# Graph layer on one core: the output computed transposed, with V's blocks as the stationary operand

## The chip, the cores and the metric

The kernel runs on one core of a Trainium2 chip. The metric is the device time of one execution in microseconds (us), as the median of several runs. TensorE, the matrix engine, is PE in the profile, its weight loads are PEld; DVE is VectorE, ACT is ScalarE, POOL is GpSimd and SP is the engine that issues most DMAs.

## The reference

```python
h = jnp.maximum(_layernorm(x, axis=-1), 0.0)
x = x + _L0_gnn_ref(h, adj, L0_gnn_x, L0_gnn_weight, L0_gnn_bias)
# with
support = jnp.concatenate((adj @ input, adj, x), axis=1)
return support @ weight + bias
```

Here x and the layer's own x (xg below) are 4096 x 256, adj is 4096 x 4096, and the weight has 256 + 4096 + 256 rows of 256, called w1, w2, w3. Both kernels use that the sum is out = x + adj @ V + xg @ w3 + bias, with V = h @ w1 + w2 (4096 x 256), so adj is read once and multiplied once.

## The kernel before

Every factor is split into a high part (rounded to the matrix engine's fp32r type) and a low part (the rest), and a product is the sum of three: high times high, high times V's low, low times V's high. ScalarE writes the high part (`split_high`, L270: aH from raw), VectorE subtracts for the low part (`split_low`, L348: aL).

V has 32 blocks of 128 rows; each block lies in SBUF as [high | low], 512 columns. The output is made in 8 groups of 512 rows; a group is 4 tiles of 128 rows, each with a PSUM bank of its own that holds [V-high sum | V-low sum]. The groups take turns between banks 0 to 3 and 4 to 7. A group runs over 16 chunks of adj (512 rows x 256 columns, 512 KB, ring of 4 buffers), and first over xg's chunk.

In `products` the stationary operand (the second argument of a matmul, which is loaded into the array) is a 128 x 128 block of adj, and V is the moving one:

```python
nc.tensor.matmul(acc[:, bank], high, v, start=first, stop=False)
return nc.tensor.matmul(acc[:, bank, 0, :], low, v[:, 0, :], start=False, stop=last)
```

So each block of adj costs a pair: L454 moves 512 columns of V, L455 moves 256. A tile takes two pairs per chunk. There are 8 x 4 x (32 + 2) = 1088 pairs, 136 in a group. At the end of a group `evacuate` on VectorE adds the two halves of each bank and x (to which POOL has added the bias) in two operations per tile, L364 and L367, and a DMA stores it.

V is made while group 0 runs, in steps of two blocks: DVE takes mean and variance (L388, L431), ACT the root, DVE the reciprocal, POOL a Newton step for it, ACT normalises (L318), TensorE transposes (L485, 4 per step), ACT takes relu and the high part (L292), DVE the low part (L373), TensorE projects by w1 (`step`, L508 to L510, 12 matmuls of 256 columns per step), DVE adds w2 (L424), and ACT and DVE split V (L296, L409). The order on each engine is written out by hand in `steps` and `step`; `groups` then runs groups 1 to 7. Engines meet through semaphores. A loop of 9 x 2 products of the identity (L535) warms TensorE up.

Of the kernel before, what the change touches and what calls it, by code (L numbers as in the profile page):

```python
# [3 lines left out]

P = 128
N = 4096
F = 256
FC = F // P
KT = N // P
TPC = 2
CHUNKS = KT // TPC
TPG = 4  # L20
ROWS = TPG * P
GROUPS = N // ROWS
RING = 4
ITER = CHUNKS // RING
EPS = 1e-5
WARMUP = 9
assert ITER == TPG


def build(nc, x, adj, xg, w1, w2, w3, bias, out):  # L30
# [8 lines left out]
    ctx = ExitStack()  # L39
    with ctx:  # L40
# [6 lines left out]

        V = sb("V", [P, KT + FC, 2, F], f32r)
        X = sb("X", [P, KT, F])
        raw = sb("raw", [P, RING, TPC, ROWS])  # L50
        aH = sb("aH", [P, RING, TPC, ROWS], f32r)
        aL = sb("aL", [P, RING, TPC, ROWS], f32r)
        xgraw = sb("xgraw", [P, FC, ROWS])
        xgH = sb("xgH", [P, FC, ROWS], f32r)
        xgL = sb("xgL", [P, FC, ROWS], f32r)
        w2s = sb("w2s", [P, RING, TPC, F])
        w1raw = sb("w1raw", [P, FC, F])
        w3raw = sb("w3raw", [P, FC, F])
        w1H = sb("w1H", [P, FC, F], f32r)
        w1L = sb("w1L", [P, FC, F], f32r)  # L60
        bias_all = sb("bias_all", [P, F])
# [3 lines left out]
        bn = sb("bn", [P, 2, TPC, 6])  # L65
        mv = sb("mv", [P, 2, TPC, 2])
        sd = sb("sd", [P, 2, TPC])
        r0 = sb("r0", [P, 2, TPC])
        nwt = sb("nwt", [P, 2, 5, TPC])
        rstd = sb("rstd", [P, 2, TPC])  # L70
        nmr = sb("nmr", [P, 2, TPC])
        xn = sb("xn", [P, 2, TPC, F])
        hH = sb("hH", [P, 2, FC, TPC * P], f32r)
        hL = sb("hL", [P, 2, FC, TPC * P], f32r)
        vf = sb("vf", [P, 2, TPC, F])
        outs = sb("outs", [P, TPG, F])

        acc = ctx.enter_context(nc.psum_tensor("acc", [P, 2 * TPG, 2, F], f32))
        hT = [acc[:, 4 + b, :, :] for b in range(2)]
        vP = [acc[:, 6 + b, :, :] for b in range(2)]


        w1_loaded, w3_loaded = sem("w1_loaded"), sem("w3_loaded")
        bias_loaded = sem("bias_loaded")
        x_first = [sem(f"x_first{i}") for i in range(RING)]
        x_loaded = [sem(f"x_loaded{i}") for i in range(RING)]
        w2_loaded = [sem(f"w2_loaded{i}") for i in range(RING)]  # L90
        adj_loaded = [sem(f"adj_loaded{i}") for i in range(RING)]
        xg_loaded = sem("xg_loaded")
        ident_zero, ident_ready = sem("ident_zero"), sem("ident_ready")
        warmed = sem("warmed")
# [3 lines left out]
        xn_ready, hT_ready = sem("xn_ready"), sem("hT_ready")  # L98
        hH_ready, h_ready = sem("hH_ready"), sem("h_ready")
        vP_ready, vf_ready = sem("vP_ready"), sem("vf_ready")  # L100
        vH_ready, v_ready = sem("vH_ready"), sem("v_ready")
        w1H_ready, w1_ready = sem("w1H_ready"), sem("w1_ready")
        w3H_ready, w3_ready = sem("w3H_ready"), sem("w3_ready")
        xgH_ready, xg_ready, xg_used = sem("xgH_ready"), sem("xg_ready"), sem("xg_used")
        aH_ready, a_ready = sem("aH_ready"), sem("a_ready")


        tile_summed = sem("tile_summed")
        biased, half_added, evacuated = sem("biased"), sem("half_added"), sem("evacuated")
        out_stored, tail_stored = sem("out_stored"), sem("tail_stored")  # L110
# [3 lines left out]
        def inside(i, last):  # L114

            return not isinstance(i, int) or 0 <= i < last

        def later(i, first):

            return not isinstance(i, int) or i >= first  # L120

        def early(i):

            return isinstance(i, int) and i < 0

        def at(i, step):
            return isinstance(i, int) and i == step

        def chunk_load(n, slot):

            return (n + (RING - slot)) * (16 // RING)

        LEAD = 4

        def steps(eng, step):
            for t in range(-LEAD, 0):
                step(t, t % RING)
            with eng.Fori(0, ITER - 1) as i:  # L140
                for u in range(RING):
                    step(i * RING + u, u)
            for t in range(CHUNKS - RING, CHUNKS):
                step(t, t % RING)


        def groups(eng, group):
            group(1, 1)
            with eng.Fori(0, (GROUPS - 2) // 2) as pair:
                group(pair * 2 + 2, 0)  # L150
                group(pair * 2 + 3, 1)

        @block.sync
        def _(sp):
            def load_adj(g, c, slot):
                sp.dma_start(raw[:, slot], adj[g, c]).then_inc(adj_loaded[slot], 16)

            def load_w2(s, slot):
                sp.dma_start(w2s[:, slot], w2[:, bass.ds(s * TPC, TPC), :]).then_inc(w2_loaded[slot], 16)


            def load_first_x(s):
                sp.dma_start(X[:, s * TPC:(s + 1) * TPC, :], x[:, s * TPC:(s + 1) * TPC, :]).then_inc(x_first[s], 16)  # L163

            load_first_x(0)
            sp.dma_start(w3raw[:], w3).then_inc(w3_loaded, 16)
            sp.dma_start(xgraw[:], xg[0]).then_inc(xg_loaded, 16)
            load_first_x(1)
            sp.dma_start(w1raw[:], w1).then_inc(w1_loaded, 16)
            load_adj(0, 0, 0)  # L170
            load_w2(0, 0)
            load_first_x(2)
            load_adj(0, 1, 1)
            load_w2(1, 1)
            load_first_x(3)
            for s in range(2, RING):
                load_adj(0, s, s)
                load_w2(s, s)
            sp.dma_start(bias_all[:], bias.to_broadcast([P, F])).then_inc(bias_loaded, 16)
            with sp.Fori(1, ITER) as i:  # L180
                for u in range(RING):
                    c = i * RING + u

                    sp.wait_ge(vf_ready, c - (RING - 1))
                    load_w2(c, u)
                    sp.wait_ge(a_ready, c - (RING - 1))
                    load_adj(0, c, u)
            with sp.Fori(1, GROUPS) as g:
                sp.wait_ge(xg_ready, g)
                sp.dma_start(xgraw[:], xg[g]).then_inc(xg_loaded, 16)  # L190
                with sp.Fori(0, ITER) as i:
                    for u in range(RING):
                        sp.wait_ge(a_ready, g * CHUNKS + i * RING + (u - (RING - 1)))
                        load_adj(g, i * RING + u, u)
# [7 lines left out]
        def _(pool):  # L202
# [5 lines left out]
            def step(t, u):  # L208
                s = t + LEAD
                b = u % 2  # L210
                if not inside(s, CHUNKS):
                    return
# [4 lines left out]
                if later(s, 2):  # L217
                    pool.wait_ge(xn_ready, s - 1)
# [345 lines left out]
```

## Time and profile before

| | before |
|---|---|
| median of 3 runs | 433.6 us |
| the runs | 432.65 to 434.7 us |
| profiled execution, its own time (span) | 432.6 us |
| TensorE busy, mean granted clock | 98% of the span, 0.995 |
| VectorE, ScalarE, GpSimd busy | 56%, 42%, 17% |
| weight loads busy | 86% |
| DMA | 84.69 MB, mean 196 GB/s |

The profiled execution is given by its span; nothing else of it lies around the span in the record. A matmul's shown duration holds its latency too, and overlaps the next; how long it holds the engine is the distance from its start to the next one's.

### The profile page before, as it was taken

The numbers are of one execution on the slowest core, as the hardware profiler recorded it, in microseconds if no ns is written. First come the engines' busy times: TensorE is split into PE (matmuls) and PEld (weight loads), VectorE is DVE, ScalarE is ACT, GpSimd is POOL, SyncE is SP. The second block draws the span as 40 slices with busy tenths as digits, with TensorE's granted clock in tenths as the row PEclk, the third lists the DMA queues.
The fourth block names the chain that finished last, engine by engine and source line by source line (L and its number), as shares of the span: only waits on it lengthen the run. The fifth ranks groups of instructions, "written<-read, shape, count | busy, mean of one in ns | idle before, by whom it ended". The sixth has DMA issues, their size and how long they took to land.

```text
span 432.6 us, 7813 instructions
## 1 busy us (share of the span) xinstructions
PE 422.4 (98%) x2468; PEld 370.1 (86%) x2468; DVE 240.7 (56%) x331; ACT 183.0 (42%) x220; POOL 72.2 (17%) x185
## 2 busy tenths in 40 slices
PE   5999999999999999999999999999999999999996
PEld 5889999988888888888888888888888888888885
DVE  3888888773456444544446355644556344645442
ACT  4767677453334233423344233423343233423320
POOL 2354453400004000220004000310004000400002
PEclk9899999999999999999999999999999999999999
DMA  7966656364576456664566356644477356645502
GB/s 267 372 216 248 221 201 237 99 197 167 177 235 239 150 188 200 238 199 146 194 217 236 135 190 223 242 165 158 182 240 239 139 181 223 234 149 194 181 13 98
DMA packets 25451, 84.69 MB, mean 196 GB/s; under 512 B 2912, under 2 KB 3552, under 8 KB 25440
## 3 DMA queue, kind: packets, MB, share of 16 engines
q1 hardware_dynamic: 23472, 77.74, 52.2%
q0 software_dynamic: 1968, 6.82, 4.3%
q8 instruction: 6, 0.10, 0.1%
q14 instruction: 5, 0.04, 0.0%
HBM read 80.35 MB, written 4.19 MB: 195 GB/s over the span
## 4 chain that ended last, share of the span: by engine, by line
PE 94%; DMA 1%; DVE 1%; issue 1%; POOL 1%; ACT 1%; SPq 0%; DVEq 0%; ACTq 0%; POOLq 0%
PE acc L454 58%; PE acc L455 29%; PE acc L508 2%; PE acc L485 2%; PE acc L509 2%; PE acc L510 2%; DMA w1raw<-w 1%; DVE outs L364 0%; ACT xn L318 0%; POOL rstd L229 0%; SPq L163 0%; DVE outs L367 0%; DVE bn L388 0%; ACT w1H L286 0%; POOL nwt L227 0%
## 5 line engine op out<-in xcount | busy, mean ns | idle before, releaser
L454 PE MATMUL acc<-V,aH 128*128 (+1 forms) x1024 | 364.3, 400 | 0.0
L455 PE MATMUL acc<-V,aL 128*128 (+1 forms) x1024 | 287.5, 281 | 0.0
L348 DVE TENSOR_TENSOR aL<-raw,aH 128x1024 fp32r<-128x1024 f32 x128 | 159.4, 1246 | 159.3 <-ACT aH L270 159.3
L454 PEld LDWEIGHTS acc<-V,aH 128*128 128x128 f32 x1024 | 192.4, 188 | 46.6
L270 ACT ACTIVATE aH<-raw 128x1024 fp32r<-128x1024 f32 x128 | 135.4, 1060 | 205.9 <-PE acc L455 205.9
L455 PEld LDWEIGHTS acc<-V,aL 128*128 128x128 f32 x1024 | 193.5, 189 | 0.0
L257 POOL DMA_DIRECT2D out<-outs x7 | 4.0, 565 | 305.2 <-DVE outs L367 305.2
L254 POOL TENSOR_TENSOR X<-X,bias_all 128x256 f32 x28 | 31.2, 1142 | 1.8 <-ACT xn L318 1.6
L454 PE MATMUL acc<-V,xgH 128*128 128x512 f32 x64 | 23.9, 410 | 0.0
L318 ACT ACTIVATE xn<-X,nmr,rstd 128x256 f32 (+1 forms) x32 | 17.4, 591 | 3.9 <-POOL nmr L231 3.5
L508 PE MATMUL acc<-w1H,hH 128*128 128x256 f32 x64 | 18.6, 290 | 0.0
L509 PE MATMUL acc<-w1L,hH 128*128 128x256 f32 x64 | 18.4, 288 | 0.0
L455 PE MATMUL acc<-V,xgL 128*128 128x256 f32 x64 | 18.4, 287 | 0.0
L510 PE MATMUL acc<-w1H,hL 128*128 128x256 f32 x64 | 18.2, 285 | 0.0
L364 DVE TENSOR_TENSOR outs<-acc,X (+1 forms) x32 | 13.4, 418 | 6.2 <-PE acc L455 6.1
L367 DVE TENSOR_TENSOR outs<-acc,outs (+1 forms) x32 | 13.6, 425 | 4.0
L292 ACT ACTIVATE hH<-acc 128x512 fp32r<-128x512 f32 x16 | 9.5, 596 | 13.9 <-PE acc L485 13.8
L454 PEld LDWEIGHTS acc<-V,xgH 128*128 128x128 f32 x64 | 12.3, 192 | 3.0
L373 DVE SCALAR_TENSOR_TENSOR hL<-acc,hH 128x512 fp32r<-128x512 f32 x16 | 11.0, 691 | 5.8 <-ACT hH L292 5.8
L485 PE MATMUL acc<-ident,xn 128*128 128x128 f32 x64 | 9.7, 275 | 4.6 <-ACT xn L318 4.6
L424 DVE TENSOR_TENSOR vf<-acc,w2s 128x512 f32<-128x512 f32 x16 | 11.1, 692 | 4.6 <-issue 3.5
L508 PEld LDWEIGHTS acc<-w1H,hH 128*128 128x128 f32 x64 | 12.4, 194 | 1.1 <-DVE hL L373 0.3
(37 smaller groups left out, 162.3 us busy)
## 6 DMA issues: line engine op xcount, KB each, us to landing
raw<-adj SPq DMA_DIRECT2D x128, 512.0 KB, 3.3
xgraw<-xg SPq DMA_DIRECT2D x8, 512.0 KB, 4.5
w2s<-w SPq DMA_DIRECT2D x16, 256.0 KB, 2.6
out<-outs POOLq DMA_DIRECT2D x7, 512.0 KB, 4.5
X<-x POOLq DMA_DIRECT2D x12, 256.0 KB, 2.9
X<-x SPq DMA_DIRECT2D x4, 256.0 KB, 6.8
out<-outs SPq DMA_DIRECT2D x4, 128.0 KB, 1.9
w3raw<-w SPq DMA_DIRECT2D x1, 256.0 KB, 3.0
```

The lines of the kernel that those rows point to most:

```text
L254: nc.gpsimd.tensor_tensor(tile, tile, bias_all[:].rearrange("p (a f) -> p a f", a=1), ALU.add).then_inc(biased, 1)
L270: nc.scalar.activation(aH[:, slot], raw[:, slot], ACT.Copy).then_inc(aH_ready, 1)
L318: last = nc.scalar.activation(xn[:, b, k, :], X[:, bass.ds(s * TPC + k, 1), :], ACT.Identity, bias=nmr[:, b, k:k + 1], scale=rstd[:, b, k: ...
L348: nc.vector.tensor_tensor(aL[:, slot], raw[:, slot], aH[:, slot].bitcast(f32), ALU.subtract)\
L364: nc.vector.tensor_tensor(o, acc[:, bass.ds(par * TPG + j, 1), 1, :], tile, ALU.add)\
L367: nc.vector.tensor_tensor(o, acc[:, bass.ds(par * TPG + j, 1), 0, :], o, ALU.add)\
L454: nc.tensor.matmul(acc[:, bank], high, v, start=first, stop=False)
L455: return nc.tensor.matmul(acc[:, bank, 0, :], low, v[:, 0, :], start=False, stop=last)
L485: last = nc.tensor.transpose(hT[b][:, f, k * P:(k + 1) * P], xn[:, b, k, f * P:(f + 1) * P], ident[:])
L508: nc.tensor.matmul(vP[b][:, k], h_high, w1H[:, f, :], start=f == 0, stop=False)
L509: nc.tensor.matmul(vP[b][:, k], h_high, w1L[:, f, :], start=False, stop=False)
L510: last = nc.tensor.matmul(vP[b][:, k], h_low, w1H[:, f, :], start=False, stop=f == FC - 1)
```

## The change

The same three products are summed, but the output is made transposed: the 256 output features lie on the partitions (two halves, nh) and 512 output rows along the bank. The stationary operand is now a 128 x 128 block of V (high or low), and the moving one is 512 rows of adj's high or low part (`sum_half`). A pass makes 1024 output rows (g = 0, 1) with 4 banks; 4 passes alternate between banks 0 to 3 and 4 to 7. A chunk is 256 columns of adj for 1024 rows (1 MB); its two k-blocks (kh) are column blocks of adj that lie 2048 apart, so V is stored and computed in that order. Within `sum_half` four matmuls in a row have the same V-high block as stationary (aH for g = 0 and 1, then aL for g = 0 and 1), then two have V-low; g changes each time, and with it the bank. The last chunk of a pass (`sum_last`) goes bank by bank instead.

Around it: aH and aL have rings of 3 buffers of 1 MB in place of 4 of 512 KB, raw stays at 4 (of 1 MB each). A bank now holds a finished sum, so evacuation is one operation of 512 columns per bank, with the bias as a per-partition scalar and x loaded transposed ahead into `res`. The normalisation's scale is left out in front of relu and applied behind the projection (`v_full`, where VectorE multiplies by rstd and adds w2), so that VectorE only subtracts the mean (`centre`) and ScalarE's normalising step is gone. w1 and w3 are loaded from ScalarE's queue. All loops are written out, and the warm-up is 14 products in place of 18. The host prepares and undoes the layouts.

```diff
-GROUPS = N // ROWS
-RING = 4
+G = 512
+PAIRS = N // (2 * P)
+STEPS = PAIRS + 1
+PASSES = N // (2 * G)
+CHUNKS = PASSES * STEPS
+RAW = 4
+HL = 3
+XRING = 4
-WARMUP = 9
+WARMUP = 14
+HALF = 2
...
+            load_x(0)
+            sp.dma_start(raw[:, 0, 0:HALF], xg[0, :, 0:HALF]).then_inc(xg_half_loaded, 16)
+            load_w2(0)
+            load_x(1)
+            sp.dma_start(raw[:, 0, HALF:], xg[0, :, HALF:]).then_inc(raw_loaded[0], 16)
+            load_chunk(1)
+            load_x(2)
+            load_w2(1)
+            load_chunk(2)
+            load_x(3)
+            load_w2(2)
+            load_chunk(3)
+            load_w2(3)
...
+            act.dma_start(w1raw[:], w1).then_inc(w1_loaded, 16)
+            act.dma_start(w3raw[:], w3).then_inc(w3_loaded, 16)
...
+            h_high(0)
+            xg_high(0)
+            deviation(1)
+            xg_high(1)
+            v_high(0)
+            h_high(1)
+            a_high(1)
...
-            def evacuate(e, par, j):
-
-                tile = X[:, bass.ds(e * TPG + j, 1), :]
-                o = outs[:, bass.ds(j, 1), :]
-                if later(e, 1):
-                    dve.wait_ge(out_stored, e * 16)
-                dve.wait_ge(biased, e * TPG + j + 1)
-
-                dve.wait_ge(tile_summed, e * (CHUNKS * TPG) + ((RING + CHUNKS - 1) * TPG + 1) + j)
-                nc.vector.tensor_tensor(o, acc[:, bass.ds(par * TPG + j, 1), 1, :], tile, ALU.add)\
-                    .then_inc(half_added, 1)
-                dve.wait_ge(half_added, e * TPG + j + 1)
-                nc.vector.tensor_tensor(o, acc[:, bass.ds(par * TPG + j, 1), 0, :], o, ALU.add)\
-                    .then_inc(evacuated, 1)
...
+                    last = nc.vector.tensor_scalar(xc[:, b, k], X[:, s % XRING, k], mv[:, b, k, 0:1], None,
+                                                   ALU.subtract)
+                last.then_inc(xc_ready, 1)
...
+                    last = nc.vector.scalar_tensor_tensor(out=vf[:, b, k], in0=vP[b][:, k], scalar=rstd[:, b, k:k + 1],
+                                                          in1=w2s[:, s % XRING, k], op0=ALU.mult, op1=ALU.add)
+                last.then_inc(vf_ready, 1)
...
+                    nc.vector.scalar_tensor_tensor(out=res[:, p % 2, j], in0=acc[:, (p % 2) * 4 + j],
+                                                   scalar=bias_s[:, j % 2:j % 2 + 1], in1=res[:, p % 2, j],
+                                                   op0=ALU.add, op1=ALU.add).then_inc(evacuated, 1)
...
-            def products(bank, high, low, v, first, last):
-
-                nc.tensor.matmul(acc[:, bank], high, v, start=first, stop=False)
-                return nc.tensor.matmul(acc[:, bank, 0, :], low, v[:, 0, :], start=False, stop=last)
...
-            def sum_tiles(c, slot, par, tiles):
-
-                for j in tiles:
-                    rows = slice(j * P, (j + 1) * P)
-                    for k in range(TPC):
-                        v = V[:, bass.ds(c * TPC + k, 1), :, :].rearrange("p a h f -> p (a h) f")
-                        last = products(par * TPG + j, aH[:, slot, k, rows], aL[:, slot, k, rows], v, False,
-                                        at(c, CHUNKS - 1) and k == TPC - 1)
-                    last.then_inc(tile_summed, 1)
...
+            def sum_half(c, kh):
+                pe.wait_ge(aL_ready, 2 * c + kh + 1)
+                i, first = pair_of(c), c % STEPS == 0 and kh == 0
+                bank = [[(pass_of(c) % 2) * 4 + g * 2 + nh for nh in range(2)] for g in range(2)]
+                for nh in range(2):
+                    n = slice(nh * P, nh * P + P)
+                    for g in range(2):
+                        nc.tensor.matmul(acc[:, bank[g][nh]], V[:, kh, i, 0, n], aH[:, c % HL, 2 * kh + g],
+                                         start=first, stop=False)
+                    for g in range(2):
+                        nc.tensor.matmul(acc[:, bank[g][nh]], V[:, kh, i, 0, n], aL[:, c % HL, 2 * kh + g],
+                                         start=False, stop=False)
+                    for g in range(2):
+                        last = nc.tensor.matmul(acc[:, bank[g][nh]], V[:, kh, i, 1, n], aH[:, c % HL, 2 * kh + g],
+                                                start=False, stop=False)
+                if kh == 1:
+                    last.then_inc(summed, 4)
+
+            def sum_last(c):
+
+                pe.wait_ge(aL_ready, 2 * c + 2)
+                for g in range(2):
+                    for nh in range(2):
+                        bank = (pass_of(c) % 2) * 4 + g * 2 + nh
+                        product(c, bank, 0, nh, g, False, False)
+                        product(c, bank, 1, nh, 2 + g, False, True).then_inc(summed, 1)
...
+            transpose(0)
+            project(0)
+            pe.wait_ge(w3L_ready, 1)
+            sum_half(0, 0)
+            transpose(1)
+            project(1)
+            sum_half(0, 1)
+            for t in range(PAIRS):
+                if t + 2 < PAIRS:
+                    transpose(t + 2)
+                pe.wait_ge(vL_ready, t + 1)
+                if t < PAIRS - 1:
+                    sum_half(t + 1, 0)
+                if t + 2 < PAIRS:
+                    project(t + 2)
+                if t < PAIRS - 1:
+                    sum_half(t + 1, 1)
+                else:
+                    sum_last(t + 1)
```

TensorE's queue in the middle of a group, before (a row is one instruction; the names are out<-moving,stationary; `L517` and ISA rows advance an address). The first lines are the end of a chunk:

```order
L455 MATMUL acc<-V,aL 128x256
L454 MATMUL acc<-V,aH 128x512
L455 MATMUL acc<-V,aL 128x256
L517 REGISTER_ALU
L454 ISA
L454 MATMUL acc<-V,aH 128x512
L455 MATMUL acc<-V,aL 128x256
L454 ISA
L454 MATMUL acc<-V,aH 128x512
```

And the same engine in the middle of a pass after the change, one half chunk, 12 matmuls:

```order
L394 MATMUL acc<-aH,V 128x512 x2
L397 MATMUL acc<-aL,V 128x512 x2
L400 MATMUL acc<-aH,V 128x512 x2
L394 MATMUL acc<-aH,V 128x512 x2
L397 MATMUL acc<-aL,V 128x512 x2
L400 MATMUL acc<-aH,V 128x512 x2
```

Pairs of 512 and 256 columns, with a block of adj loaded for each matmul, became runs of 512 columns with V's blocks loaded: 24 matmuls where the same work took 32.

VectorE's queue at the start, before, from xg's low part to the first chunk's low part:

```order
L353 TENSOR_TENSOR xgL<-xgraw,xgH 128x1024
L388 BN_STATS bn<-X 128x6 x2
L431 BN_AGGR mv<-bn 128x2 x2
L401 TENSOR_TENSOR w1L<-w1raw,w1H 128x512
L436 RECIPROCAL r<-sd 128x2
L373 SCALAR_TENSOR_TENSOR hL<-acc,hH 128x512
L388 BN_STATS bn<-X 128x6 x2
L431 BN_AGGR mv<-bn 128x2 x2
L348 TENSOR_TENSOR aL<-raw,aH 128x1024
```

And after, from w3's low part to the second hL (xc is x less its mean; each L269 row is half of xg's chunk):

```order
L337 TENSOR_TENSOR V<-w3raw,V 128x2x256
L300 SCALAR_TENSOR_TENSOR hL<-acc,hH 128x512
L269 TENSOR_TENSOR aL<-raw,aH 128x1024
L275 BN_STATS bn<-X 128x6 x2
L284 BN_AGGR mv<-bn 128x2 x2
L290 TENSOR_SCALAR xc<-X,mv 128x256 x2
L296 RECIPROCAL r<-sd 128x2
L312 SCALAR_TENSOR_TENSOR vf<-acc,rstd,w2s 128x256 x2
L269 TENSOR_TENSOR aL<-raw,aH 128x1024
L318 TENSOR_TENSOR V<-vf,V 128x2x256
L300 SCALAR_TENSOR_TENSOR hL<-acc,hH 128x512
```

The low part of the first h (hL) moved ahead of xg's low part and waits for no scaling; the next h's low part stands behind both halves of xg, v_full and V's low part.

## Rows read from the trace of the kernel before

**Rows 1.** The page, part 1: busy time of each engine, share of span.

```profile
PE 422.4 (98%) x2468; PEld 370.1 (86%) x2468; DVE 240.7 (56%) x331; ACT 183.0 (42%) x220; POOL 72.2 (17%) x185
```

**Rows 2.** The chain of waits, TensorE: us in total, times, longest us.

```profile
PE acc L485 <- ACT xn L318: 4.6, 3, 3.2
```

**Rows 3.** Windows: us, busy of PE, PEld, DVE, ACT, POOL, PEclk, DMA share, GB/s.

```profile
11.80:15.20 3.40, 3.40 (x16) 3.10 (x15) 2.71 (x6) 2.85 (x6) 1.95 (x9) 0.50 1.04 403
92.30:428.50 336.20, 336.20 (x1905) 291.49 (x1904) 166.68 (x176) 121.41 (x115) 35.13 (x35) 1.00 0.55 189
```

**Rows 4.** Timeline, TensorE, groups 1 to 7: first and last matmul.

```profile
92.26 0.40 PE L454 MATMUL acc<-V,xgH 128*128 128x512 f32 x1
...
428.52 0.28 PE L455 MATMUL acc<-V,aL 128*128 128x256 f32 x1
```

**Rows 5.** Timeline, TensorE, one projection and the matmul behind it.

```profile
32.89 0.28 PE L508 MATMUL acc<-w1H,hH 128*128 128x256 f32 x1
33.01 0.28 PE L509 MATMUL acc<-w1L,hH 128*128 128x256 f32 x1
33.12 0.28 PE L510 MATMUL acc<-w1H,hL 128*128 128x256 f32 x1
...
34.33 0.39 PE L454 MATMUL acc<-V,aH 128*128 x1
```

**Rows 6.** Timeline, TensorE, first products at the lower clock.

```profile
12.20 0.63 PE L454 MATMUL acc<-V,xgH 128*128 128x512 f32 x1
12.63 0.41 PE L455 MATMUL acc<-V,xgL 128*128 128x256 f32 x1
```

**Rows 7.** Timeline, TensorE, group 3, consecutive.

```profile
200.03 0.40 PE L454 MATMUL acc<-V,aH 128*128 x1
200.26 0.28 PE L455 MATMUL acc<-V,aL 128*128 x1
200.38 0.40 PE L454 MATMUL acc<-V,aH 128*128 x1
```

**Rows 8.** Weight load of the projection's second matmul, grouped by line and form.

```profile
L509 PEld LDWEIGHTS acc<-w1L,hH 128*128 128x128 f32 x64 | 12.4, 194 | 0.0
```

**Rows 9.** Timeline, TensorE, chunk 3: transposes in front of a product pair.

```profile
30.34 0.60 PE L485 MATMUL acc<-ident,xn 128*128 128x128 f32 x4
...
31.02 0.28 PE L455 MATMUL acc<-V,aL 128*128 x1
```

**Rows 10.** Timeline of the start: warm-up, first transposes, first moments.

```profile
1.85 5.74 PE L535 MATMUL acc<-ident 128*128 128x128 f32 x36 [1.85 <-POOL ident L205]
10.82 0.66 PE L485 MATMUL acc<-ident,xn 128*128 128x128 f32 x4 [3.23 <-ACT xn L318]
4.38 0.25 DVE L431 BATCH_NORM_AGGREGATE mv<-bn 128x2 f32<-128x6 f32 x2
```

**Rows 11.** Other engines' work, grouped by line and form: busy us, mean ns.

```profile
L348 DVE TENSOR_TENSOR aL<-raw,aH 128x1024 fp32r<-128x1024 f32 x128 | 159.4, 1246 | 159.3 <-ACT aH L270 159.3
L270 ACT ACTIVATE aH<-raw 128x1024 fp32r<-128x1024 f32 x128 | 135.4, 1060 | 205.9 <-PE acc L455 205.9
L364 DVE TENSOR_TENSOR outs<-acc,X x28 | 11.7, 418 | 0.0
L373 DVE SCALAR_TENSOR_TENSOR hL<-acc,hH 128x512 fp32r<-128x512 f32 x16 | 11.0, 691 | 5.8 <-ACT hH L292 5.8
L292 ACT ACTIVATE hH<-acc 128x512 fp32r<-128x512 f32 x16 | 9.5, 596 | 13.9 <-PE acc L485 13.8
L388 DVE BATCH_NORM_STATS2 bn<-X 128x6 f32 x24 | 8.9, 411 | 0.0
```

**Rows 12.** The end: last VectorE row; the page's DMA issues with landing times.

```profile
429.88 0.43 DVE L367 TENSOR_TENSOR outs<-acc,outs 128x256 f32<-128x256 f32 x1
raw<-adj SPq DMA_DIRECT2D x128, 512.0 KB, 3.3
out<-outs SPq DMA_DIRECT2D x4, 128.0 KB, 1.9
```

More of the change, by code:

```diff
@@ L118, in later @@
[L118 to L144, printed above, removed]
@@ L147, in groups @@
[L147 to L151, printed above, removed]
+        vH_ready, vL_ready = sem("vH_ready"), sem("vL_ready")
+        w1H_ready, w1L_ready = sem("w1H_ready"), sem("w1L_ready")
+        w3H_ready, w3L_ready = sem("w3H_ready"), sem("w3L_ready")
+        aH_ready, aL_ready, summed = sem("aH_ready"), sem("aL_ready"), sem("summed")
+        evacuated = sem("evacuated")
@@ L188, in _ @@
[L188 to L194, printed above, removed]
-            for j in range(TPG):
-                sp.wait_ge(evacuated, (GROUPS - 1) * TPG + j + 1)
-                sp.dma_start(out[GROUPS - 1, :, j, :], outs[:, j, :]).then_inc(tail_stored, 16)
@@ L206, in _ @@
                                     pattern=[[-1, P]], channel_multiplier=1).then_inc(ident_ready, 1)
[L208 to L212, printed above, removed]
-                var, mean = mv[:, b, :, 1], mv[:, b, :, 0]
-                half, r15, negmean, sq, cube = (nwt[:, b, k, :] for k in range(5))
-                r = r0[:, b]
+            pool.dma_start(bias_s[:], bias).then_inc(bias_loaded, 16)
@@ L259, in _, with load_res @@
[L259 to L262 removed]
+                pool.wait_ge(newton, s * 5 + 5)
+                nc.gpsimd.tensor_tensor(rstd[:, b], cube, r15, ALU.add).then_inc(rstd_ready, 1)
+            def load_res(p):
+                pool.dma_start(res[:, p % 2], xt[p]).then_inc(res_loaded[p % 2], 16)
@@ new lines, in _ @@
+            invert(1)
+            v_full(0)
+            xg_low(1)
+            v_low(0)
+            h_low(1)
+            moments(2)
+            centre(2)
+            a_low(1)
+            v_full(1)
+            invert(2)
+            moments(3)
+            centre(3)
+            invert(3)
+            for t in range(PAIRS):
+                if t + 4 < PAIRS:
+                    moments(t + 4)
+                if t + 2 < PAIRS:
+                    h_low(t + 2)
+                if t + 1 < PAIRS:
+                    v_low(t + 1)
+                if t + 4 < PAIRS:
+                    centre(t + 4)
+                a_low(t + 2)
+                if t + 2 < PAIRS:
+                    v_full(t + 2)
+                if t + 4 < PAIRS:
+                    invert(t + 4)
@@ L532, in _, with product @@
-            pe.wait_ge(ident_ready, 1)
-            with pe.Fori(0, WARMUP):
-                for b in range(2):
-                    nc.tensor.matmul(vP[b][:, 0, 0:P], ident[:], ident[:], start=True, stop=True)
-            steps(pe, step)
-            groups(pe, group)
+            def product(c, bank, kh, nh, block, first, last):
+                i = pair_of(c)
+                n = slice(nh * P, nh * P + P)
+                high, low = aH[:, c % HL, block], aL[:, c % HL, block]
+                nc.tensor.matmul(acc[:, bank], V[:, kh, i, 0, n], high, start=first, stop=False)
+                nc.tensor.matmul(acc[:, bank], V[:, kh, i, 1, n], high, start=False, stop=False)
+                return nc.tensor.matmul(acc[:, bank], V[:, kh, i, 0, n], low, start=False, stop=last)
@@ L540 @@
+            for c in range(STEPS, CHUNKS):
+                if c % STEPS == 0 and pass_of(c) >= 2:
+                    pe.wait_ge(evacuated, 4 * (pass_of(c) - 1))
+                if c % STEPS == STEPS - 1:
+                    sum_last(c)
+                else:
+                    sum_half(c, 0)
+                    sum_half(c, 1)
 def kernel(x, adj, L0_gnn_x, L0_gnn_weight, L0_gnn_bias):
```

577 lines of the change are left out of this document (245 added, 332 removed).

## The prediction

> **What bounds the kernel now.** I read the page's busy line first: TensorE is busy 98% of the span [rows 1]. Then the waits of TensorE, which all lie in the first 26 us: 4.6 us for the normalised x, 3.2 of it at once [rows 2]. From group 1 on it never waits, and its clock is granted in full [rows 3]. So the time is a sum over TensorE's instructions plus a start and a tail, and the question is what one instruction costs. The shown durations overlap, so I take distances between starts.
>
> Groups 1 to 7 run from 92.26 us to the start of the last matmul at 428.52 [rows 4]; with 0.12 for that one this is 336.4 us for 7 x 136 = 952 pairs, 353.3 ns a pair of 512 + 256 columns. Every pair is alike in the timeline, whether it stays in its bank or enters the next. Two further prices: a projection's 12 matmuls of 256 columns take 34.33 - 32.89 = 1.44 us, 120 ns each [rows 5]; four transposes in front of a product add 31.02 - 30.34 - 0.24 = 0.44 us [rows 9].
>
> The sum for before: 1088 pairs x 353.3 = 384.4; 192 projection matmuls x 120 = 23.0; 16 sets of transposes x 0.44 = 7.0; together 414.4. The first transposes start at 10.82 [rows 10]. The stream ends at 428.64, so waits and slow clock behind 10.82 cost 428.64 - 10.82 - 414.4 = 3.4. Start and stalls together are 14.2. The tail from 428.64 to the end is 4.0. Total 432.6, the profiled execution's time; the median of the runs is 433.6, 1.0 more.
>
> **The matmuls.** Columns streamed stay the same: 1088 x 768 = 1632 x 512 = 835,584. What changes is how they are cut: 1632 matmuls of 512 where there were 1088 of 512 and 1088 of 256. The price f of a 512 followed by a 512 has no row. Three readings of it:
>
> - The pair less a 256 at the projection's price: 353.3 - 120 = 233.3 ns.
> - The direct distance from L454's start to L455's, 0.23 here, the rest of the pair to the next L454 being 0.12 [rows 7]; starts are rounded to 0.01, which leaves room up to 236.
> - If the surcharge is proportional to columns, twice the projection's: 240. If it is the same for each matmul, however long: at the lower clock 512 columns took 12.63 - 12.20 = 0.43 [rows 6] with the clock at 0.50 [rows 3], so at the full clock pure streaming is 0.213 for 512 and 0.107 for 256; the pair holds 33 above that, 16.7 a matmul, and f = 230. The floor is 213.
>
> I take 233.3: both prices in it are measured at the full clock. The main sum becomes 1632 x 233.3 = 380.8, less by **3.6 us**. One ns of f is 1.63 us.
>
> I give nothing for the shared stationary block. In the projection L508 and L509 already have the same stationary in a row, and L509 is still preceded by a weight load of its own, 194 ns [rows 8]; the steps at 32.89, 33.01 and 33.12 are as long as all others [rows 5]. A load that is issued anyway runs beside the matmul before it, and a 512 gives it more cover than a 256. I give nothing for the bank that changes either: before, the bank changes at every second pair, and such pairs cost what the others do. What no row shows is a 512 followed by another bank.
>
> The Trainium skill, "TensorE: Matmul & The Clock Gate", section "Back-to-back issue gap", puts a warm matmul at its columns over 2.4 GHz plus 2.5 ns. For the pair of before that is 325 ns; the trace has 353.3 and does not agree. What it would make of the change is the second rival below.
>
> Projection and transposes keep their numbers: 192 and 64, 23.0 and 7.0.
>
> **The start.** The warm-up begins at 1.85; 36 records took 5.74 [rows 10], 28 take 28/36 of it, until 6.3. Mean and variance of the first x are there at 4.38 + 0.25 = 4.63 [rows 10]. Before, the transposes then wait for root, Newton step and normalising, until 10.82. After, VectorE only subtracts the mean: two operations of 128 x 256. That tensor_scalar has no row; the nearest, a tensor_tensor of this size, is 0.42 [rows 11], so ready at 5.5. The first transposes start when the warm-up ends, at 6.3. Then, with 0.60 for relu, 0.69 for each 512-wide VectorE operation, 1.06 and 1.25 for the halves of xg (as L270 and L348, 128 x 1024), 0.82 for the moments and 0.84 for centring or v_full [rows 11]:
>
> - transposes end 6.7; relu 7.3; hL 8.0; projection 8.0 to 9.5 (stall 1.3);
> - xg's first half: ScalarE to 8.4, VectorE to 9.7; 12 products 9.7 to 12.5 (stall 0.2);
> - transposes of step 1 to 12.9. Its hL stands behind moments, centring, v_full, xg's second half and V's low part: 9.7 + 1.9 + 0.2 + 0.8 + 1.25 + 0.7 + 0.7 = 15.2; stall 2.2;
> - projection and 12 products to 19.4, transposes, 12 products to 22.7. Meanwhile VectorE does two more moments and centrings, v_full and the first full chunk's low part (2048 wide, 2 x 1.25 = 2.5 at most), then moments and hL of step 2: ready at 23.9; stall 1.2.
>
> Stalls 4.9, start and stalls 6.3 + 4.9 = 11.2 against 14.2: **-3.0 us**. From there a step of V takes TensorE 24 x 0.233 + 1.44 + 0.44 = 7.5 us and VectorE about 0.8 + 0.7 + 0.7 + 1.1 + 2.5 + 0.85 + 0.15 = 6.8, so VectorE catches up. It is 90% busy there; each further 0.1 us per step would be hidden up to 0.7. This stretch lasts 16 steps, 120 us, twice as long as before, with the same V to make. The loads: 1 MB per 5.6 us is the rate of before. x for step 4 is queued behind 3 MB of chunks; it has to be in by 22, and in the stretch of 11.80 to 15.20 the queues moved 403 GB/s [rows 3], by which the 6.75 MB ahead need 17 us from 2 us on. Tight; a miss costs 1 to 3 us.
>
> The clock: before, after 3.23 us without work it fell to 0.50 for a stretch of 3.4 us [rows 3]. After, the longest stall is 2.2. If it falls too, half of 3.4, 1.7 us, is lost. I do not charge it.
>
> **Rings and evacuation.** aH's buffer of chunk c is free when chunk c-3 is summed, 11.2 us ahead of its use; ScalarE and VectorE need at most 2 x 1.06 + 2 x 1.25 = 4.6 of these. At a pass's end VectorE does four evacuations of 0.69, 2.8 us, ahead of a low part that has some 6 us of slack. Hidden; without that cover it would be 2.8 for each of 3 passes.
>
> **The tail.** Before: last VectorE operation ends at 429.88 + 0.43, the end is 2.3 later, with 128 KB per DMA that land in 1.9 [rows 12]. After: one evacuation of 0.69 instead of 0.42 + 0.43 and what was queued, but 256 KB. Between 1.9 for 128 KB and 3.3 for 512 KB [rows 12] I take 2.5, 0.6 more. 0.2 + 0.1 + 0.7 + 2.9 = 3.9 against 4.0: nothing.
>
> **Sum.** 432.6 - 3.6 - 3.0 = 426.0; the median of before lies 1.0 above its profile, so 427.
>
> **Rivals.**
> - Slower: 512 after 512 costs 240 or more, because the surcharge goes with the columns and the 256 of the pair was the cheap one. 1632 x 240 = 391.7, total 436.9, median 438. For: two projections' 256 make 240. Against: the pair is 7 ns shorter than three 256s. It decides from f = 237.3 on (426.0 + 1.63 x 4.0 = 432.6). 12%.
> - The surcharge vanishes, by the change of bank or the shared block. Pure streaming is 213; with a few ns to spare, 216 gives 352.5, 28 less, total 398. For: a 512 has never been followed by another bank. Against: no other place shows a price for either. By the Trainium skill's formula above it would be this, 216. 13%; another 7% for part of it, 222 to 229.
> - VectorE does not keep up while V is made (x late, or its operations 10% longer beside the others): 16 steps that are 0.3 to 0.6 us longer, +5 to +10, total 431 to 437. 6%.
> - My forecast, f 230 to 237 and the start as worked out: 62%, 421 to 433.
>
> **Numbers.** Range: from f = 226 (415) to f = 238.5 (435), which leaves out most of the second rival and part of the first. The own range of the forecast is 421 to 433. A change of 0.5% (2.2 us) is about what measurement tells from none here. Faster by more than that means under 431.4: the second rival's 20 and most of the forecast's 62, together 0.72. Same: 0.15. Slower: 0.13.
>
> **What would show it.** In the profile after: starts of consecutive products 0.233 apart, whether the stationary is the same or not and whether the bank changes or not (`sum_last`, bank by bank, is the comparison); as many weight loads as matmuls; first transposes at 6.3, TensorE's waits near 5 us in all and before 25 us; a pass of 408 products 95.2 us; VectorE about 90% busy while V is made. Wrong if products are 0.216 or 0.240 apart, if weight loads are fewer, or if TensorE waits for aL or hL beyond 30 us.

## The result and the profile after

The changed kernel takes 418.6 us (median of 5 runs, 418.28 to 422.03) against 433.6: a ratio of 0.966, interval 0.963 to 0.970. It is 15.0 us faster, where 6.6 were forecast. The figure lies in the stated range (415 to 435), but below the forecast's own range of 421 to 433, and the gain is more than twice the forecast one: the direction and the place were right, two sizes were not.

The page of the profile after: part 1, the clock line of part 2, and three lines of part 5.

```profile
PE 410.5 (98%) x1916; PEld 343.3 (82%) x1916; DVE 225.6 (54%) x264; ACT 152.4 (36%) x121; POOL 24.7 (6%) x110
PEclk9799999999999999999999999999999999999999
...
L394 PE MATMUL acc<-aH,V 128*128 128x512 f32 x512 | 160.2, 394 | 0.0
L397 PE MATMUL acc<-aL,V 128*128 128x512 f32 x512 | 158.4, 391 | 0.0
L397 PEld LDWEIGHTS acc<-aL,V 128*128 128x128 f32 x512 | 96.4, 188 | 20.8
```

TensorE is still busy 98% of the span, as in [rows 1]. Its 2468 matmuls became 1916, and there are still as many weight loads as matmuls: four matmuls in a row share a block in the code, and each loads it again (L397 has 512 of 512, as L509 had in [rows 8]).

Passes 1 to 3 have no waits. The timeline gives the first of their 1224 products and the last:

```profile
138.94 0.62 PE L394 MATMUL acc<-aH,V 128*128 128x512 f32 x2
...
416.15 0.39 PE L385 MATMUL acc<-aL,V 128*128 128x512 f32 x1
```

(416.15 - 138.94) / 1223 = 226.7 ns from start to start, where the pair of [rows 4] took 353.3. The L383 to L385 rows are `sum_last`, bank by bank; a few of them, and the tail's last rows:

```profile
414.79 0.39 PE L385 MATMUL acc<-aL,V 128*128 128x512 f32 x1
...
415.02 0.39 PE L383 MATMUL acc<-aH,V 128*128 128x512 f32 x1
...
415.25 0.39 PE L384 MATMUL acc<-aH,V 128*128 128x512 f32 x1
...
415.47 0.39 PE L385 MATMUL acc<-aL,V 128*128 128x512 f32 x1
...
416.58 0.75 DVE L327 SCALAR_TENSOR_TENSOR res<-acc,bias_s,res 128x512 f32<-128x512 f32 x1 [0.61 <-PE acc L385]
```

Steps of 0.22 to 0.23 here too, with six matmuls in one bank. The start, from TensorE's timeline, ScalarE's, VectorE's, and the window in which the clock is low (columns as in [rows 3]):

```profile
1.53 5.60 PE L443 MATMUL acc<-ident 128*128 128x128 f32 x28 [1.53 <-POOL ident L155]
6.96 0.60 PE L421 MATMUL acc<-ident,xc 128*128 128x128 f32 x4
10.63 0.58 PE L435 MATMUL acc<-w1H,hH 128*128 128x256 f32 x1 [3.07 <-DVE hL L300]
...
19.55 0.39 PE L435 MATMUL acc<-w1H,hH 128*128 128x256 f32 x1 [1.41 <-DVE hL L300]
```

```profile
8.62 0.63 ACT L236 ACTIVATE V<-w3raw 128x512 fp32r<-128x512 f32 x1 [2.96 <-DMA w3raw<-w]
9.16 0.58 ACT L220 ACTIVATE hH<-acc 128x512 fp32r<-128x512 f32 x1
```

```profile
9.28 0.69 DVE L337 TENSOR_TENSOR V<-w3raw,V 128x512 fp32r<-128x512 f32 x1 [2.62 <-ACT V L236]
9.89 0.68 DVE L300 SCALAR_TENSOR_TENSOR hL<-acc,hH 128x512 fp32r<-128x512 f32 x1
```

```profile
9.60:16.40 6.80, 5.77 (x20) 5.09 (x21) 6.41 (x14) 2.95 (x5) 2.33 (x6) 0.50 1.02 417
```

w3's splitting stands ahead of the first relu on ScalarE and ahead of the first hL on VectorE, and w3 lands at 8.6 us. TensorE waits 3.07 us, then runs at half the clock (0.50 in the window) until 16.4. This profiled execution is the longest of the five (422.03, mean clock 0.991); the others have a span of 416.5 to 416.9 and a clock of 0.998 to 1.0.

The sum for the profiled execution: 1632 products x 226.67 = 369.9; projection 23.0; transposes 7.1; the stream ends at 416.38, so start and stalls are 416.4 - 400.0 = 16.4; tail 3.8. Total 420.2. In an execution whose clock stays up, start and stalls are 13.0 and the total is 416.8.

Not all of that lies in the start. While V is made, nothing waits, but a step is a little longer than its parts. Two steps' transposes, and the window 30 to 120 us (columns as in [rows 3]):

```profile
31.52 0.60 PE L421 MATMUL acc<-ident,xc 128*128 128x128 f32 x4
...
38.94 0.60 PE L421 MATMUL acc<-ident,xc 128*128 128x128 f32 x4
```

```profile
30.00:120.00 90.00, 90.00 (x486) 76.86 (x485) 70.63 (x141) 37.02 (x47) 14.50 (x74) 1.00 0.59 220
```

A step takes 7.42 us, where 24 x 0.2267 + 1.44 + 0.44 is 7.32. Over 16 steps this is some 1.6 us of the 13.0, by estimate.

### The profile page after: what moved, and what is told of

The parts are those of the page before. It is cut to its first block, busy times and chain, and to the rows that moved or that the text cites. A ratio compares the mean times of both kernels' runs of the same rounds, so it can differ in the third digit from the quotient of the medians.

```text
span 420.2 us, 4749 instructions
## 1 busy us (share of the span) xinstructions
PE 410.5 (98%) x1916; PEld 343.3 (82%) x1916; DVE 225.6 (54%) x264; ACT 152.4 (36%) x121; POOL 24.7 (6%) x110
## 4 chain that ended last, share of the span: by engine, by line
PE 95%; DMA 2%; DVE 2%; issue 1%; ACT 0%; ACTq 0%; DVEq 0%
PE acc L394 27%; PE acc L400 27%; PE acc L397 27%; PE acc L435 2%; PE acc L436 2%; PE acc L437 2%; DMA w3raw<-w 2%; PE acc L384 2%; PE acc L385 2%; PE acc L383 2%; PE acc L421 1%; DVE hL L300 0%; DVE bn L275 0%; DVE vf L312 0%; DVE res L327 0%
## 5 line engine op out<-in xcount | busy, mean ns | idle before, releaser
L263 DVE TENSOR_TENSOR aL<-raw,aH 128x2048 fp32r<-128x2048 f32 x67 | 153.5, 2292 | 153.5 <-ACT aH L206 153.5
L206 ACT ACTIVATE aH<-raw 128x2048 fp32r<-128x2048 f32 x67 | 128.2, 1914 | 174.7 <-PE acc L400 163.9
L394 PE MATMUL acc<-aH,V 128*128 128x512 f32 x512 | 160.2, 394 | 0.0
L397 PE MATMUL acc<-aL,V 128*128 128x512 f32 x512 | 158.4, 391 | 0.0
L400 PE MATMUL acc<-aH,V 128*128 128x512 f32 x512 | 158.3, 390 | 0.0
L397 PEld LDWEIGHTS acc<-aL,V 128*128 128x128 f32 x512 | 96.4, 188 | 20.8
L400 PEld LDWEIGHTS acc<-aH,V 128*128 128x128 f32 x512 | 96.4, 188 | 20.4
L394 PEld LDWEIGHTS acc<-aH,V 128*128 128x128 f32 x512 | 94.6, 189 | 17.9
L300 DVE SCALAR_TENSOR_TENSOR hL<-acc,hH 128x512 fp32r<-128x512 f32 x16 | 11.0, 690 | 19.1 <-ACT hH L220 19.1
L327 DVE SCALAR_TENSOR_TENSOR res<-acc,bias_s,res 128x512 f32<-128x512 f32 x16 | 11.2, 744 | 9.7 <-PE acc L385 9.7
L312 DVE SCALAR_TENSOR_TENSOR vf<-acc,rstd,w2s 128x256 f32<-128x256 f32 x32 | 13.9, 477 | 0.1
L275 DVE BATCH_NORM_STATS2 bn<-X 128x6 f32<-128x256 f32 x32 | 11.8, 410 | 3.4 <-DMA X<-xn 3.4
L436 PEld LDWEIGHTS acc<-w1L,hH 128*128 128x128 f32 x64 | 12.7, 198 | 0.6
L437 PEld LDWEIGHTS acc<-w1H,hL 128*128 128x128 f32 x64 | 12.7, 198 | 0.0
L383 PE MATMUL acc<-aH,V 128*128 128x512 f32 x32 | 12.4, 389 | 0.0
L384 PE MATMUL acc<-aH,V 128*128 128x512 f32 x32 | 12.4, 389 | 0.0
```

What stands on the lines that cost most here:

```text
L206: nc.scalar.activation(aH[:, c % HL], raw[:, c % RAW], ACT.Copy).then_inc(aH_ready, 2)
L263: nc.vector.tensor_tensor(aL[:, c % HL], raw[:, c % RAW], aH[:, c % HL].bitcast(f32), ALU.subtract)\
L275: last = nc.vector.bn_stats(bn[:, s % 2, k, :], X[:, s % XRING, k])
L312: last = nc.vector.scalar_tensor_tensor(out=vf[:, b, k], in0=vP[b][:, k], scalar=rstd[:, b, k:k + 1], in1=w2s[:, s % XRING, k], op0=ALU.mu ...
L383: nc.tensor.matmul(acc[:, bank], V[:, kh, i, 0, n], high, start=first, stop=False)
L384: nc.tensor.matmul(acc[:, bank], V[:, kh, i, 1, n], high, start=False, stop=False)
```

## The experiments

The kernel before measured 433.5 to 434.3 beside them. The two kernels with cut products, the one with all products 512 wide and the one with the narrow block ran once each, so their times have no interval; what is read from them are distances inside one profile. "A half chunk" is 12 products of 512 columns, or what they were cut into.

**Order of the products.** `sum_half` bank by bank:

```diff
-                for nh in range(2):
-                    ...
+                for g in range(2):
+                    for nh in range(2):
+                        last = product(c, bank[g][nh], kh, nh, 2 * kh + g, first, False)
```

> The changed kernel with the products of every half chunk issued bank by bank: three matmuls in a row go into one bank, and neighbours share a V block only in two of three. Theory A (only the width of the neighbours matters): distances between starts stay at 226.7 ns, time as the changed kernel, within 1 us. Rival B (the order with shared blocks and changing banks is what made 512 columns cheap): distances go back to about 233 ns, 1536 x 6.7 = 10 us more, about 429.

Measured: 418.7 (418.38 to 420.24), ratio 0.967 (0.964 to 0.969). The 1224 products of passes 1 to 3 are 226.7 ns apart. This order still shares V's block between two of three products; the all-512 kernel below, where no two in a row share a block, has 226.7 too. So neither the shared block nor the changing bank is worth anything; rival B is out.

**Width of the products.** Two kernels cut the products of the middle chunks, another pattern in each pass, with the same result:

```diff
+                    last = nc.tensor.matmul(acc[0:cols, bank, lo:hi], V[:, kh, i, h, nh * P:nh * P + cols],
+                                            part[:, c % HL, 2 * kh + g, lo:hi], start=False, stop=False)
```

> The changed kernel, its 15 middle chunks of passes 1 to 3 with 512-column matmuls cut narrower, work and output the same. Pass 1 goes 512, 256, 512, 256; pass 2 all 256; pass 3 384, 128. Theory A (a matmul streams at 0.443 ns per column, but the next start comes no sooner than 120 ns, the time of a weight load): per half chunk, pass 1 at least 8 x 346.7 = 2.77 us and, by the pair of the kernel before, 8 x 353.3 = 2.83; pass 2 24 x 120 = 2.88; pass 3 12 x (170 + 120) = 3.48. Rival C (cost goes with columns only, V as the moving operand was the dear part): every pass 12 x 226.7 = 2.72 us. Time about 31 us above the changed kernel by A, equal to it by C.

> As the run before, with pass 1 512, 256, 256; pass 2 all 128; pass 3 320, 192. Theory A: per half chunk 6 x 466.7 = 2.80 us; 48 x 120 = 5.76; 12 x (141.7 + 120) = 3.14; in all about 107 us more than the changed kernel. Rival C: 2.72 in each pass, no more time. If the alternation itself costs 6.7 ns at each turn from 256 to 512, pass 1 is 2.84.

Measured: 450.8 and 511.9 us. TensorE's timeline of the first, in pass 1, 2 and 3 (a merged row x8 holds eight matmuls and names the form of its first):

```profile
150.84 0.40 PE L430 MATMUL acc<-aL,V 128*128 128x512 f32 x1
151.08 0.28 PE L430 MATMUL acc<-aH,V 128*128 128x256 f32 x1
151.19 0.40 PE L430 MATMUL acc<-aL,V 128*128 128x512 f32 x1
...
250.14 1.12 PE L430 MATMUL acc<-aH,V 128*128 128x256 f32 x8
251.10 0.28 PE L430 MATMUL acc<-aL,V 128*128 128x256 f32 x1
...
349.82 1.02 PE L430 MATMUL acc<-aH,V 128*128 128x384 f32 x6
350.69 0.68 PE L430 MATMUL acc<-aL,V 128*128 128x384 f32 x3
```

and of the second, in pass 1 and 2:

```profile
150.19 1.09 PE L430 MATMUL acc<-aH,V 128*128 128x512 f32 x6
151.12 0.63 PE L430 MATMUL acc<-aL,V 128*128 128x512 f32 x3
...
249.99 1.06 PE L430 MATMUL acc<-aL,V 128*128 128x128 f32 x8
250.88 0.50 PE L430 MATMUL acc<-aH,V 128*128 128x128 f32 x3
```

A step from 150.84 to 151.19 is a pair; eight 256s take 0.96; eight 128s 0.89. Medians over the 30 half chunks of each pass, divided by what is in them:

| cut | half chunk, us | ns | less columns / 2.4 GHz |
|---|---|---|---|
| 512 (uncut) | 2.72 | 226.7 | 13.3 |
| 256 | 2.88 | 120.0 | 13.3 |
| 512, 256, 256 | 2.80 | 466.7 for three | 40.0, or 3 x 13.3 |
| 512, 256 | 2.83 | 353.7 for two | 33.7, or 2 x 13.3 + 7.1 |
| 384, 128 | 3.44 | 286.7 for two | 73.3 |
| 320, 192 | 3.10 | 258.6 for two | 45.3 |
| 128 | 5.36 | 111.7 | 58.3 |

So a matmul costs its columns plus 13.3 ns, not less than 111.7 ns, and strictly alternating 512 and 256 costs some 7 more for each pair. Rival C is out. Theory A had the shape right, but not its prices: the floor is 111.7, not 120 (so the second kernel took 93 us more than the changed one, not 107), and cost does not go with columns alone. The pass with 512, 256, 256 shows no extra at all (2.80, where 6.7 ns at each turn from 256 to 512 would have made 2.84). With 192 taken as 111.7, 320, 192 gives 146.7 + 111.7 = 258.4; 384, 128 gives 285.0. Both fit within 2 ns.

**Roles.** Blocks of adj stay stationary as before, but all products are 512 wide:

```diff
-                return nc.tensor.matmul(acc[:, bank, 0, :], low, v[:, 0, :], start=False, stop=last)
+                return nc.tensor.matmul(acc[:, bank], low, v, start=False, stop=last)
```

> The kernel before with L455 moved over both halves of V's block, so that all its product matmuls are 512 wide; it adds low times low, which the kernel before leaves out. Blocks of adj stay the stationary operand. Theory A: 2176 x 226.7 = 493.2 us for the products in place of 384.4, total 541. Rival C (V as moving operand is dearer, 233 to 236 whatever the neighbour): 2176 x 235 = 511, total 559.

Measured: 540.9. The timeline has the first and the last of the 1904 products of groups 1 to 7:

```profile
103.93 0.39 PE L454 MATMUL acc<-V,xgH 128*128 128x512 f32 x1
...
535.28 0.39 PE L455 MATMUL acc<-V,aL 128*128 128x512 f32 x1
```

431.35 / 1903 = 226.7 ns again. At 512 columns it makes no difference whether V or adj is stationary; the width of the products alone explains the distance.

**The pair's extra.** The kernel before with its products regrouped, by two and by eight:

```diff
...
+                    for k in range(TPC):
+                        nc.tensor.matmul(acc[:, par * TPG + j], aH[:, slot, k, rows], vs[k], start=False, stop=False)
+                    for k in range(TPC):
+                        last = nc.tensor.matmul(acc[:, par * TPG + j, 0, :], aL[:, slot, k, rows], vs[k][:, 0, :],
+                                                start=False, stop=at(c, CHUNKS - 1) and k == TPC - 1)
```

(For groups of eight, the loop over the tiles stands inside, once around each of the two.)

> The kernel before, with the two pairs of a tile in a chunk issued as 512, 512, 256, 256 instead of 512, 256, 512, 256; nothing else. The cuts gave N/2.4 + 13.3 ns for a matmul of N columns and 6.7 ns more for each pair of 512 and 256. Theory A (the 6.7 comes at each turn from one width to the other): half of the turns go, 544 x 6.7 = 3.6 us less, ratio 0.992; if two equal ones in a row already clear it, 7.3 less, 0.983. Rival D (the 6.7 belongs to having loads of adj blocks close together, whatever the order): no change.

> The kernel before with all 512-column matmuls of a chunk first (8, in the first group 6 and 2), then all its 256-column ones. If the extra 6.7 ns of a pair come at turns between widths: 346.7 + little per pair, 384.4 less 7.0 for all, so 426 to 427 against 433.6, ratio 0.984, and still 7.3 above the changed kernel's products, the fixed 13.3 ns of 544 more matmuls. If grouping by two had already given all: 0.989 again.

Measured: by two 429.3, ratio 0.989 (0.986 to 0.992); by eight 430.1, 0.993 (0.990 to 0.996). By two, a timeline row of two 512s and one of two 256s:

```profile
200.28 0.63 PE L474 MATMUL acc<-V,aH 128*128 x2
200.75 0.39 PE L476 MATMUL acc<-V,aL 128*128 x2
200.98 0.62 PE L474 MATMUL acc<-V,aH 128*128 x2
```

By eight:

```profile
201.79 2.00 PE L474 MATMUL acc<-V,aH 128*128 x8
203.63 1.11 PE L478 MATMUL acc<-V,aL 128*128 x8
204.58 1.78 PE L474 MATMUL acc<-V,aH 128*128 x7
```

Four matmuls in 0.70 make 0.35 a pair, over groups 1 to 7 348.3 ns; by eight it is 349.2. The order matters, so rival D is out. But "a fixed price at each turn" fell as well: half the turns leave a quarter of the extra 6.7, an eighth of the turns more than a third. The medians of the distances in the traces say where it sits. In the pairs of before, from a 512 to the 256 behind it are 236 ns and from the 256 to the next 512 are 118. By two, both 512s take 233, the 256s 115 and 119. By eight, the 256s take 113, 119 and then 120 each, and the 512s behind them 233, 236, 228, 233, 231, until the last three are back at 227. So next to 256s a 512 is dearer than among its own kind, and a 256 behind a 512 a little cheaper. What inside the engine does that stays open.

**The block's columns.** Middle chunks with a stationary block of 64 columns:

> The changed kernel, where in the 15 middle chunks of passes 1 to 3 the stationary block is only 64 columns wide; it leaves out half of the output features there. Pass 1 cuts every 512 into four of 128, pass 2 goes 512, 256, 512, 256, pass 3 stays at 512. Theory E (the floor of 111.7 ns and the 13.3 ns are time of the load, which goes with the block's columns): 128 wide falls to 67 ns or so, a half chunk of pass 1 to about 3.2 us from 5.36, and 512 below 226.7; total about 436. Rival F (both are fixed for each matmul): 5.36 us and 226.7 ns stay, total about 500.

Measured: 426.5 us. The edit is cols = 64 in the matmul shown for the cuts. Timeline in pass 1, 2 and 3:

```profile
169.81 0.82 PE L430 MATMUL acc<-aH,V 128*64 128x128 f32 x11
170.47 0.64 PE L430 MATMUL acc<-aL,V 128*64 128x128 f32 x8
...
300.21 0.39 PE L430 MATMUL acc<-aL,V 128*64 128x512 f32 x1
300.44 0.27 PE L430 MATMUL acc<-aH,V 128*64 128x256 f32 x1
300.55 0.39 PE L430 MATMUL acc<-aL,V 128*64 128x512 f32 x1
...
399.68 1.09 PE L430 MATMUL acc<-aH,V 128*64 128x512 f32 x4
400.60 0.61 PE L430 MATMUL acc<-aL,V 128*64 128x512 f32 x2
```

128 wide falls to 60.0 ns (half chunk 2.88 us), a pair to 340.0, but 512 stays, at 230.0. The weight load of these chunks, grouped by line and form:

```profile
L430 PEld LDWEIGHTS acc<-aH,V 128*64 128x64 f32 x1560 | 140.2, 134 | 34.0
```

A load is shown with 134 ns where one of 128 columns has 188: 54 less, and the floor fell by 51.7. So the floor of 111.7 is the load of the next block. The fixed cost of a 512 is not: it did not fall (13.3 became 16.7, which is unexplained). Theory E holds for the floor and fails for the 512's fixed part; hence the 426.5 us, where it expected 436. The alternation's extra goes with the block's columns at least in part: in pass 2 a 512 takes 228 by the median, no more than its 230 among 512s, where it took 236 against 226.7 with 128 columns. How the pair's fall of 13.3 divides between that and the fixed part of the 256 is not shown, as no pass had only 256s with the narrow block.

The Trainium skill, "TensorE: Matmul & The Clock Gate", section "LDWEIGHTS (loading the stationary operand)", gives the load as the block's columns over 1.2 GHz. By estimate that is 107 and 53 ns; the floors of 111.7 and 60.0 agree to within 7.

**The start.** Three edits, each on top of the last: w3 behind the first h (on ScalarE, shown here, and on VectorE); xg's second half ahead of the second projection; the third h ahead of the fourth moments, and the second full chunk's low part ahead of the fifth.

```diff
             deviation(0)
+            h_high(0)
             act.wait_ge(w3_loaded, 16)
             nc.scalar.activation(V[:, :, PAIRS, 0, :], w3raw[:], ACT.Copy).then_inc(w3H_ready, 1)
-            h_high(0)
...
             transpose(1)
+            sum_half(0, 1)
             project(1)
-            sum_half(0, 1)
...
             invert(2)
+            h_low(2)
             moments(3)
...
+            v_low(1)
+            a_low(2)
+            v_full(2)
+            moments(4)
```

> The changed kernel with w3's splitting moved behind the first h on ScalarE and VectorE, nothing else. If w3's late landing holds up the first hL: the first projection starts at about 8.8 us instead of 9.7 to 10.6, the wait before it is about 1.4 us in every run, the clock does not fall behind it; 0.7 us less in most runs, about 417.9, and none near 422. If the first products wait for w3 and xg anyway: no change in the median.

> The same, and TensorE takes the second half of xg's products before the second projection instead of after it. The 1.4 us in which it waited for the second hL are then filled with 12 products: 1.4 us less than the run with w3 behind h, about 416.5. If VectorE's backlog sets the start instead (its low part of the first full chunk comes at 23 us), the wait turns up at the next step and less than 0.5 is gained.

> The run with the start reordered (w3 behind h, xg's second half ahead of the second projection), and VectorE and ScalarE now take the third h ahead of the fourth step's moments and centring, and the low part of chunk 2 ahead of the fifth step's. If VectorE's order of work is what holds TensorE in the first 24 us: the wait of 1.2 us before the third projection goes, 1.2 to 1.8 us less than the changed kernel, about 417.0. If its sheer amount holds it: the wait turns up before the second full chunk's low part, and the time is that of the reordered start, 418.3.

> The changed kernel once more, as the reference of the next run on the same chip: 418.6 in most runs, and about 3.4 more in a run where the clock falls behind the wait for the first hL.

Measured: w3 behind h 419.0 (418.71 to 419.13), reordered 418.3 (417.98 to 418.94), h first 418.5 (418.31 to 418.58), the changed kernel again 418.9 (418.32 to 421.07). Ratios 0.965, 0.964, 0.965, 0.967, with intervals that overlap: none of the three is faster than the changed kernel by more than the measurement tells. TensorE's waits (us in total, times, longest), first the changed kernel again, then h first, with the window 10 to 30 us of each:

```profile
PE acc L435 <- DVE hL L300: 4.3, 2, 2.9
...
10.00:30.00 20.00, 18.52 (x103) 15.54 (x103) 19.09 (x46) 9.05 (x14) 6.81 (x25) 1.00 0.97 389
```

```profile
PE acc L443 <- DVE hL L301: 2.1, 2, 1.4
...
PE acc L402 <- DVE aL L270: 1.2, 1, 1.2
PE acc L402 <- DVE aL L264: 0.4, 1, 0.4
...
10.00:30.00 20.00, 18.32 (x95) 15.34 (x96) 18.21 (x43) 8.63 (x13) 5.08 (x19) 1.00 0.98 391
```

The wait for hL shrinks from 4.3 to 2.1, and waits for aL take its place. The first of them is for xg's low part, without which no product can start. VectorE's timeline has it in the changed kernel again and with w3 behind h (in h first it starts at 9.86), and from h first the second full chunk's low part:

```profile
9.89 1.23 DVE L269 TENSOR_TENSOR aL<-raw,aH 128x1024 fp32r<-128x1024 f32 x1
...
10.02 1.23 DVE L269 TENSOR_TENSOR aL<-raw,aH 128x1024 fp32r<-128x1024 f32 x1 [0.17 <-ACT aH L214]
...
25.01 2.29 DVE L264 TENSOR_TENSOR aL<-raw,aH 128x2048 fp32r<-128x2048 f32 x1 [1.15 <-ACT aH L206]
```

Moving w3 behind h brings hL forward, but not xg's low part: ScalarE still splits w3, once it has landed, ahead of xg, and the first products need both. So the second branch of that run's expectation held, and no gain in the median is what it says. Whether the amount of work or its order sets the rest is open. For the amount speaks that in the changed kernel VectorE is busy 19.1 of 20 us, the queues 0.97, and that the second full chunk's low part starts at 25.1, 25.0 and 25.0 us in the changed kernel, the reordered start and h first. Against it, in h first VectorE is busy only 18.2 and stands idle 1.15 us in front of that low part, until ScalarE has its high part. No run loaded w3 earlier or took work away.

With w3 ahead of h (the changed kernel, bank by bank, and again), 4 of 15 runs lie above 420; behind it, none of 13. That may be the order's doing, but four high runs spread over 28 by chance would all fall in the first 15 one time in 15. That the clock's fall behind the wait of 3.07 us makes a run high is seen in one profile (422.03, clock 0.991). The other three have mean clocks of 0.995 and 0.996 and lie 1.6 to 2.5 us above the median of the first runs, not the 3.4 expected; no profile shows them. In the profile of the changed kernel again the wait was 2.87 us, and the granted clock stayed at 1.00.

## Why the prediction was right or wrong

**Bound and place: right.** The time is a sum over TensorE's matmuls; no other engine became the bound, and the gain came from the products: 1632 x 226.67 = 369.9 against 384.4, 14.5 us less.

**Shared block and changing bank, at nothing: right.** Every matmul still loads its block, and bank by bank costs the same.

**The price of a 512: wrong in size.** The step was "the pair less a 256 at the projection's price", f = 233.3; it is 226.7, and 1632 x 6.67 = 10.9 us more gain than forecast is this term. The start (1.8) and the step from profile to median (0.8) took some of it back; 15.0 less 6.6 is 8.4. It took the prices as additive. They are not: 226.7 + 120.0 = 346.7, and the pair costs 353.3. The projection's 256 was measured among 256s, the pair among alternating widths, and the difference of the two priced a 512 among 512s with the alternation's 6.7 in it. The second reading, the direct distance of 0.23 with room up to 236, had the same fault: beside a 256 it is 236 ns, but among 512s 226.7. Of the 14.5, half (1088 x 6.67 = 7.3) is the alternation that is gone, half (544 x 13.33 = 7.3) the fixed cost of 544 fewer matmuls. The third reading, the same surcharge on each matmul, was the right kind; with the extra inside it gave 230.

**The rivals.** The slower one, cost proportional to columns, is out: the surcharge is fixed. The vanishing surcharge is out too. The Trainium skill, "TensorE: Matmul & The Clock Gate", section "Back-to-back issue gap", was on its side with the columns over 2.4 GHz plus 2.5 ns. By estimate that is 216 ns; the traces have 226.7 for this fp32r stream and do not agree. VectorE kept up while V was made: from 30 to 120 us TensorE is never idle. VectorE is busy 78% there (70.63 of 90), not about 90% as forecast. The prediction also calls this stretch twice as long as before; by its own prices a step of before is 8 x 0.353 + 1.44 + 0.44 = 4.7 us, so it is 1.6 times, and nothing hangs on it.

**The start: wrong.** Forecast 11.2 us of start and stalls, measured 13.0, and 16.4 where the clock fell, against 14.2 before. The step that failed is the chain "relu 7.3; hL 8.0" and "VectorE to 9.7" for xg's first half: it left out that w3's splitting stands ahead of all of them and that w3 arrives late. On SP's queue it took 3.0 us before; second on ScalarE's queue, beside x and xg, it took 7.4. The first hL was ready at 10.57, and at 9.75 in the changed kernel again; xg's low part was ready at 11.1 there and at 11.1 in h first. Putting w3 behind h mended the first and not the second, and gained nothing. The first stall was 3.07 and 2.87, not 1.3, and "the longest stall is 2.2" was thus wrong. Behind 3.07 the granted clock was 0.50, as behind 3.23 before, and the fall was not charged; of the 3.4 between the two executions 0.8 is the later first projection (10.63 against 9.81). The second stall, 2.2 forecast, was 1.4 and ends on the way from transposes over relu to hL; the third, 1.2, did not come. A further 1.6 or so are the steps of V that are longer than their parts; the prediction put that at nothing.

The warm-up was scaled from before to 4.5 us. It took 5.60 here and 4.91 to 6.27 in the profiles of the start's experiments and of bank by bank. Bank by bank had the longest, with its first transposes at 7.64, and the same span of 416.8, so this did not decide.

**From profile to median: wrong by 0.8.** A run of the changed kernel reads 1.8 us above its own span in all 5 runs. The kernel before, in the 25 runs beside the experiments, reads 1.5 to 1.7 above its own span. The 1.0 taken from before compared a median with the span of one other execution.

**Tail, transposes, projection, rings, evacuation: right**, 3.8 for 3.9, 7.1 for 7.0, a projection 1.45 for 1.44 in the steady steps, and no wait behind them.

## What to carry to other kernels

Price a matmul from a stretch of its own kind: subtracting one stream's price from another's leaves what mixing costs in the result. For fp32r products here, use full 512-column moving operands, avoid alternating widths, and never go so narrow that the next block's load, 112 ns for 128 columns, shows; at 512 columns, which operand is stationary and which bank comes next is free. In the start, look at what stands ahead of the first operation on each engine's queue and when its load lands, and follow every path to the first product: mending one of two gained nothing.

## What the runs showed of the hardware

- A 512-column fp32r matmul takes 226.7 ns from start to start, a 256 120.0, a 128 111.7 with a 128-column block and 60.0 with a 64-column one. The shown load of a block falls with it, from 188 to 134.
- Alternating 512 and 256 takes 353.3 to 353.7, 512, 256, 256 only 466.7 (the plain sum), and two and two 696.7. Behind eight 256s, five 512s in a row are dear, 228 to 236. Issued by two and two, the kernel before is 1.1% faster (0.986 to 0.992).
- A block that stays the same is loaded again for each matmul: 1916 loads for 1916 matmuls.
